# Graph network on one core: table blocks copied to fixed places by the sync engine in the picking passes that keep no one-hots

## What was changed

In the passes with `keep` false, SyncE loads two block numbers for every pair of groups and issues two copies within SBUF, each of one block of `T3` (128 partitions of 192 bfloat16 values) to one of sixteen slots, six pairs ahead at the start and in the steps after it. TensorE waits for a pair's two copies and reads the block from its slot, at an address that is fixed in the code; it loads no block numbers in these passes. The passes with `keep` true compute and load as before. TensorE's loop goes over 16 groups instead of 8, SyncE's over 8 pairs instead of 4, in all five passes.

```diff
--- before.py
+++ after.py
@@ -877,6 +877,9 @@
         lay = Carve(work_sb, 7168)
         OHT = [lay.take(C * P).bitcast(BF16) for _ in range(4)]
         EV = [lay.take(C * W3).bitcast(BF16) for _ in range(4)]
+        own_t = [lay.take(W3 // 2).bitcast(BF16) for _ in range(16)]
+        s_ot = [sem(f"s_ot{f}") for f in range(8)]
+        n_ot = [0]
         lay = Carve(work_sb, 7168)
         M = [lay.take(2 * C * W3).bitcast(BF16) for _ in range(4)]
         part_sum = [lay.take(D) for _ in range(2)]
@@ -920,6 +923,7 @@
             row_bank = [ps[0], ps[1], ps[6], ps[7]]
             b0 = n_e[0] * NG
             d0 = n_e[0] * (NG // 8) * 16
+            w0 = n_ot[0] * (NG // 16) * 32
             q = q_e
             mv = msg3.rearrange("(g p) w -> p g w", p=P)
             with nc.Block() as block:
@@ -932,21 +936,24 @@
                             pe.wait_ge(q["oht"], b0 + t - 3)
                         row_to_all(o, row_bank[u % 4], u, turn).then_inc(q["row"], 1)
 
-                    def step(t, u, turn):
+                    def step(t, u16, turn16):
+                        u, turn = u16 % 8, turn16 * 2 + u16 // 8
                         if there(t + 3, NG):
                             spread(t + 3, (u + 3) % 8, turn + (u + 3) // 8)
-                        if u == 0:
+                        if keep and u == 0:
                             blk[0] = block_of(mybir.EngineType.PE, o, t, 8)
+                        if not keep and u % 2 == 0:
+                            pe.wait_ge(s_ot[u16 // 2], w0 + 32 * (turn16 + 1))
                         pe.wait_ge(q["oht"], b0 + t + 1)
                         need(pe, q["ev"], b0 + t - 1)
+                        table = T3[:, bass.ds(blk[0][u], 1), :] if keep else own_t[u16]
                         for j in range(C):
                             to = ps[2 + 2 * (u % 2) + j // 2][:, (j % 2) * W3:(j % 2 + 1) * W3]
-                            last = nc.tensor.matmul(to, oht(u)[:, j * P:(j + 1) * P],
-                                                    T3[:, bass.ds(blk[0][u], 1), :], start=True, stop=True)
+                            last = nc.tensor.matmul(to, oht(u)[:, j * P:(j + 1) * P], table, start=True, stop=True)
                         last.then_inc(q["mm"], 1)
                     for t in range(3):
                         spread(t, t, 0)
-                    schedule(pe, NG, 8, 3, 0, step)
+                    schedule(pe, NG, 16, 3, 0, step)
 
                 @block.vector
                 def _(dve):
@@ -972,7 +979,18 @@
 
                 @block.sync
                 def _(sp):
-                    def step(t, u, turn):
+                    def tables(t, u):
+
+                        if there(t - 8, NG // 2):
+                            sp.wait_ge(q["mm"], b0 + 2 * t - 14)
+                        blk = block_of(mybir.EngineType.SP, o, t * 2, 2)
+                        for k in range(2):
+                            sp.dma_start(own_t[2 * u + k].unsqueeze(1), T3[:, bass.ds(blk[k], 1), :]).then_inc(s_ot[u], 16)
+
+                    def step(t, u8, turn8):
+                        u, turn = u8 % 4, turn8 * 2 + u8 // 4
+                        if not keep and there(t + 6, NG // 2):
+                            tables(t + 6, (u8 + 6) % 8)
                         if keep:
                             sp.wait_ge(q["oht"], b0 + 2 * t + 2)
                             sp.dma_start(oh_kept[o][:, bass.ds(t * (2 * C * P), 2 * C * P)], OHT[u]
@@ -980,11 +998,15 @@
                         sp.wait_ge(q["ev"], b0 + 2 * t + 2)
                         sp.dma_start(mv[:, bass.ds(t * 2, 2), :], EV[u].rearrange("p (g w) -> p g w", g=2)
                                      ).then_inc(s_ed[u], 16)
-                    schedule(sp, NG // 2, 4, 0, 0, step)
+                    if not keep:
+                        for t in range(6):
+                            tables(t, t)
+                    schedule(sp, NG // 2, 8, 6, 0, step)
                     for f in range(4):
                         sp.wait_ge(s_ed[f], d0 + 16 * (NG // 8))
                         if keep:
                             sp.wait_ge(s_ek[o][f], 16 * (NG // 8))
+            n_ot[0] += not keep
             n_e[0] += 1
 
         def gather_pass(o, first_steps, counts=False):
```

## What the kernel has to compute

```python
def _sage_conv(h, src, dst, n_nodes, W_l, b, W_r):      # layer 0, two hops
    msg = h[src]
    summed = jax.ops.segment_sum(msg, dst, num_segments=n_nodes)
    cnt = jax.ops.segment_sum(jnp.ones((src.shape[0],), h.dtype), dst, num_segments=n_nodes)
    agg = summed / jnp.maximum(cnt, 1.0)[:, None]
    return agg @ W_l.T + b + h @ W_r.T

def _propagate(edge_index, x):                          # layer 1, three hops
    row, col = (edge_index[0], edge_index[1])
    n = x.shape[0]
    deg = jax.ops.segment_sum(jnp.ones_like(col, dtype=x.dtype), col, num_segments=n)
    deg = jnp.maximum(deg, 1.0)
    norm = 1.0 / jnp.sqrt(deg[row] * deg[col])
    messages = norm[:, None] * x[col]
    return jax.ops.segment_sum(messages, row, num_segments=n)

edge_index = jnp.stack([src, dst])
x = _layernorm(x + _L0_gnn_ref(x, edge_index, ...), axis=-1)
x = _layernorm(x + _L1_gnn_ref(edge_index, x), axis=-1)
x = _layernorm(x + _L2_gnn_ref(x, ..., edge_index, edge_type_32), axis=-1)
x = _layernorm(x + _L3_gnn_ref(x, edge_index, edge_attr_32, ...), axis=-1)
```

## Where the time went without the edit

| | before |
|---|---|
| time, median of 3 | 17128.33 us |
| the profiled execution's own time | 17117.83 us |
| its span | 17115.6 us |
| mean granted TensorE clock | 0.744 |
| TensorE matmuls busy | 11759.2 us (69%) |
| TensorE weight loads busy | 9128.9 us (53%) |
| VectorE busy | 12224.2 us (71%) |
| ScalarE busy | 6594.9 us (39%) |
| GpSimd busy | 6134.4 us (36%) |

### One profiled run, no edit

One profiled execution on the slowest core, in us unless ns is written; L12 is line 12 of the kernel. 1 busy time (PEld: TensorE's weight loads), 2 busy tenths in 40 slices (PEclk: granted clock), 3 DMA queues, 4 the chain that ended last, 5 costly groups with the idle time before them and its releaser, 6 DMA issues. The chain is left out here.

```text
span 17115.6 us, 361104 instructions
## 1 busy us (share of the span) xinstructions
PE 11759.2 (69%) x80912; PEld 9128.9 (53%) x80913; DVE 12224.2 (71%) x55073; ACT 6594.9 (39%) x16986; POOL 6134.4 (36%) x6549
## 2 busy tenths in 40 slices
PE   2677773266567547656655754888887888868998
PEld 2566663234544334433433433877777766756665
DVE  5766664367867876787787787778786777775666
ACT  0122220054046016205404600766665655644444
POOL 0577776603711730470271173233331233310000
PEclk9655555576578567657756755999998989978999
DMA  4011113576555557664554453843335633322222
GB/s 194 19 27 27 27 27 108 149 274 238 154 126 181 156 114 272 199 149 145 168 156 133 175 156 88 252 141 94 93 92 160 204 87 88 87 62 60 73 72 64
DMA packets 1294270, 2178.65 MB, mean 127 GB/s; under 512 B 169896, under 2 KB 945006, under 8 KB 1293550
## 3 DMA queue, kind: packets, MB, share of 16 engines
q1 hardware_dynamic: 999918, 1423.27, 24.8%
q0 software_dynamic: 293888, 751.22, 17.8%
HBM read 1193.72 MB, written 980.15 MB: 127 GB/s over the span
## 5 line engine op out<-in xcount | busy, mean ns | idle before, releaser
L1011 POOL DMA_INDIRECT work<-msg,gidx x2720 | 2624.2, 965 | 4511.9 <-ACT gidx L1000 3780.7
L1077 PE MATMUL ps<-work,za 128*128 128x192 bf16 x10880 | 1815.9, 343 | 1806.1 <-DVE za L1029 1091.3
L958 DVE TENSOR_SCALAR work<-ps,iota_p 128x512 bf16<-128x512 f32 x2720 | 1986.9, 749 | 1016.4 <-PE ps L905 988.2
L968 ACT CAST work<-ps 128x768 bf16<-128x768 f32 x2720 | 2111.4, 800 | 1072.4 <-PE ps L944 1031.6
L1077 PEld LDWEIGHTS ps<-work,za 128*128 128x128 bf16 x10880 | 1267.2, 130 | 2207.5 <-DVE za L1029 1216.8
L944 PE MATMUL ps<-za,work 128*128 x10880 | 1749.0, 297 | 624.8 <-DVE work L958 518.0
L1029 DVE TENSOR_SCALAR za<-iota,za 128x128 bf16<-128x128 bf16 x10880 | 2145.9, 286 | 33.3 <-ACT za L1003 33.3
L944 PEld LDWEIGHTS ps<-za,work 128*128 128x128 bf16 x10880 | 1089.7, 115 | 1511.7 <-issue 1383.6
L1332 POOL DMA_INDIRECT work<-msg,gidx x1088 | 1028.2, 945 | 2207.7 <-ACT gidx L1342 1940.3
L568 POOL DMA_INDIRECT rec_a<-work x1568 | 1557.7, 993 | 506.9 <-issue 476.5
L1448 DVE SCALAR_TENSOR_TENSOR work<-work,ps 128x96 f32<-128x96 f32 x4352 | 1110.6, 311 | 640.3 <-issue 355.8
(11 more groups left out here) (285 smaller groups left out, 23341.9 us busy)
## 6 DMA issues: line engine op xcount, KB each, us to landing
msg<-work SPq DMA_DIRECT2D x1360, 384.0 KB, 2.4
work<-oh_kept_b SPq DMA_DIRECT2D x408, 512.0 KB, 4.3
msg<-work SPq DMA_DIRECT2D x544, 264.0 KB, 3.5
za<-oh_kept_a SPq DMA_DIRECT2D x272, 512.0 KB, 3.9
oh_kept_a<-work SPq DMA_DIRECT2D x272, 256.0 KB, 2.5
oh_kept_b<-work SPq DMA_DIRECT2D x272, 256.0 KB, 2.5
work<-msg,gidx POOLq DMA_INDIRECT x3808
rec_a<-nodes SPq DMA_DIRECT2D x68, 576.0 KB, 16.4
```

The costliest lines, as they stand in the source:

```text
L958: nc.vector.tensor_scalar(oht(u), row_bank[u % 4], iota_p[:], None, ALU.is_equal).then_inc(q["oht"], 1)
L968: nc.scalar.copy(EV[u // 2][:, (u % 2) * C * W3:(u % 2 + 1) * C * W3].rearrange("p (h w) -> p h w", h=2), ps2[1 + u % 2][:].rearrange("p ( ...
L1011: pool.indirect_dma_start(M[u][:, k * C * W3:(k + 1) * C * W3], None, msg3[:, :], bass.IndirectOffsetOnAxis(gidx[u][:, k:k + 1], 0)).then_ ...
L1077: last = nc.tensor.matmul(ps[4 + u % 4][:, 0:W3], S[u % 4][:, j * P:(j + 1) * P], m[:, j * W3:(j + 1) * W3], start=(j == 0), stop=(j == C ...
```

## Timing with the edit

The edit cost 3.4% of the run time.

The changed kernel takes 17718.46 us, the median of 4 runs (17711.41 to 17724.53), beside 17125.12 us for the kernel before in the same comparison: ratio 1.0344, 95% interval 1.0326 to 1.0362. That is slower, as forecast, but by about 593 us where 82 were forecast, and outside the range.

What follows compares the result with a forecast made beforehand. SyncE was taken to bound the three passes without one-hots: 2.25 us a pair, 272 pairs 612 us, 27 more than today, 82 us for three passes: 17128 + 82 = 17210 us, range 16960 to 17370.

Steps and rivals of the forecast that it cites:

- TensorE's stop for its register load: Three passes without one-hots: a 1.19 us load once in eight groups starves ScalarE; removing it could give 400 us.
- SyncE lacks throughput: Three passes without one-hots: SyncE needs 2.25 us a pair, above today's 2.15 and ScalarE's 1.60.
- looking ahead: SyncE's loads and copies in the three passes: issuing ahead doesn't help an engine that lacks throughput; no size given.
- the DMA engines would have room: DMA engines, 48.9% busy, stay under full load with 128 short packets a group more, though some stores may be delayed.
- the sum for SyncE: SyncE's work in the three passes: 0.69 + 0.6 + 0.85 + about 0.1 = 2.25 us a pair.
- a store step of 0.69: SyncE's existing store step, from 273.0 of 400 us waiting over 185 issues: 0.69 us.
- a load of 0.6: SyncE's own load of two block numbers for each pair: 0.6 us, as on VectorE.
- two copies of 0.85 together: SyncE's two copies a pair, each an issue of 0.37 us at most and a little address work: 0.85 us.
- 0.1 for a wait: SyncE's extra wait for each pair of groups: about 0.1 us.
- The strongest way to the other side: Short two-number loads and overlapping issues: SyncE 1.85 us a pair, pass 503 us, kernel about 16880 us; faster 0.33.

Runs made afterwards that it cites:

- the added part alone: Changed kernel, but TensorE loads block numbers itself and reads T3 at register addresses as before; SyncE's loads, copies, stores and TensorE's waits for copies stay: 17723.06 us.

## Afterwards

### Why the direction was right and the size wrong

**The main cause.** In the three changed passes the sync engine has no time left. For each pair of groups it runs, one behind the other, a load of two block numbers, two copy issues and a store issue; this takes 3.00 us, where the pass took 2.15 us a pair before, and SyncE's 273.0 us of waits in 400 became none in 300. 0.85 us x 272 pairs x 3 passes = 694 us, and the passes grew by 695 us in sum; 103 us came back in the two passes that keep one-hots. With the sync engine's loads quartered (one of eight numbers for four pairs, and copies four pairs ahead instead of six) and all copies and stores kept, the kernel took 17169 us, 1.0028 times the kernel before (1.0019 to 1.0038), instead of 17718 us. With one copy a pair left out instead, it took 17191 us.

**What held.** The prediction said that TensorE's stop for its register load starved ScalarE and that taking it away could be worth 400 us if nothing else bound. It could be worth more: with SyncE neither loading nor copying and TensorE reading its slots without a wait, a pass took 409 us instead of 585. Part of that may come from TensorE's clock, granted 1.00 there and 0.80 to 0.85 before; how much was not separated. It also said that the gain would not be had because SyncE lacks throughput and that looking ahead can't help that. This was the mechanism: with the added part alone, TensorE otherwise as before, the kernel took 17723 us, the same as with the whole change. And it said that the DMA engines would have room: they were busy 47.3%, and with the copies cut to one partition the kernel took 17713 us.

**The step that failed: the sum for SyncE, 2.25 us a pair.** Its terms were a store step of 0.69, a load of 0.6, two copies of 0.85 together and 0.1 for a wait.

- The load was taken from VectorE's row, 0.598 us; that row is of the whole trace, where VectorE loads eight numbers in other passes. On SyncE a load of two numbers took 0.80 us, and quartering the loads showed 0.89 us for one with its address work: 0.29 us short.
- The copies were sized by the store's issue, 0.37 us, called the most that one could take. A copy whose source address in SBUF is in a register took 0.50 us to issue, and leaving one of two out saved 0.66 us a pair: two cost 1.32 us, 0.47 us more than the sum had. The bare issue was also not the step: in the kernel before, a store step was 0.69 us (400 us less 273.0 of waits, over 185 stores) around an issue of 0.37 us, and this overhead was counted for the store and hardly for the copies.
- The store step and the wait, 0.69 and 0.1 us, fill what is left: 0.89 + 1.32 + 0.69 + 0.10 = 3.00 us. No run prices these two alone. SyncE's timeline after agrees for the store: 0.29 us from the end of the copies to its issue and 0.38 us of issue.

0.75 us x 816 pairs = 612 us were missed there. A sum that sits just above the old pace (2.25 against 2.15) is a poor base for a narrow answer: a miss of a third in it turned 82 us into nearly 700, since only what exceeds the old pace shows.

The Trainium skill's page "DMA: Bandwidth & Descriptors", section "Latency and other measured facts", gives about 600 ns as the floor of a `tensor_load`. The traces agree for VectorE (median 0.598 us) and for TensorE's shortest (0.587 us), but not for ScalarE, with a median of 0.547 us, nor for SyncE, whose shortest took 0.467 us; there the measurements decide. SyncE's typical one in the changed passes was 0.80 us.

**The term left out.** The loops over 16 groups and 8 pairs were also put into the two passes that keep one-hots. They went from 601 to 572 us and from 648 to 574 us. The prediction had no term for this. 17210 + 612 - 103 = 17719 us, and 17718 were measured. So this gain hid part of the miss: without it the time would have been about 17821 us, an estimate. In the second of these passes TensorE's granted clock was 0.72 before and 0.81 after. Which of the two longer loops gave the 103 us, and what part the clock has in it, was not tested.

**The strongest way to the other side**, by the prediction, was that a load of two numbers is much shorter than one of eight, so that SyncE needs only 1.85 us a pair. The load's time hardly depends on how many it fetches: 0.80 us for two, 0.93 us for eight, both on SyncE. Fetching few at a time is what made it dear.

**TensorE's clock was a follower.** In the changed passes it was granted 0.50 to 0.51 (1.2 GHz) where it had 0.80 to 0.85 before. At that level its multiplications of two groups of a pair still started 1.03 us apart, and then it waited 0.72 or 1.17 us for ScalarE, in pairs that took 3.00 us on average. With the same TensorE code but for its waits for copies, and SyncE only storing, it was granted 1.00 (2.4 GHz). ScalarE's idle time in the changed kernel is mostly put down to stores, which again are late because SyncE issues them late, not because the transfer is slow: a store still lands 2.4 us after its issue, as before.

### What to carry to other kernels

An engine that only issues transfers has a capacity like any other: count every register load, address step, wait and issue of one turn in series, with the overhead that the engine's own rows show around a bare issue, and compare the sum with the pace of the loop before moving work to it. Load as many data-dependent numbers per register load as registers allow, since eight cost hardly more than two (0.93 against 0.80 us here). When the engine that issues the transfers stops showing any waits in the profile (273.0 us in 400 before, none in 300 after), suspect it first, even if the profile puts the other engines' waits down to a DMA.

### What the runs showed of the hardware that was not expected

- A register load of eight numbers costs differently by engine: medians of 0.598 us on VectorE, 0.547 us on ScalarE and 0.93 us on SyncE. It isn't one number within an engine either. On SyncE a load of two took 0.80 us in the loop, but 0.47 us in the first turns of a pass, which are written out ahead of the loop; why was not tested. The kernel after, 4904 to 4924 us:

```profile
L902 SPq TENSOR_LOAD <-tblk x8: 472/473/1054, 4905.0 to 4922.3; - x8
```

- A copy's issue on SyncE did not become shorter with its size: 0.50 us for 128 partitions of 384 bytes, 0.53 us for one partition; the store of 384 KB from a fixed place took 0.38 us.
- Two evictions of 0.80 us back to back took 1.50 us together, and 544 of them 409 us, 0.753 us each: the duration of a single one is not quite ScalarE's pace. One such pair in the kernel after:

```profile
8308.32 0.38 SPq L999 DMA_DIRECT2D msg<-work  x1
8310.83 1.50 ACT L975 CAST work<-ps 128x768 bf16<-128x768 f32 x2 [1.52 <-DMA msg<-work]
```
